# Cross keys projected with channels on partitions, two batch rows at a time

### What does this kernel compute?

```python
x = x + self_attention(layernorm(x))
# cross attention, with ctx (8, 128, 512):
q = heads(layernorm(x) @ Wq)            # 32 heads of 128
k = heads(ctx @ Wk)                     # 8 heads of 128
v = heads(ctx @ Wv)
k = k * cos[pos] + rotate_half(k) * sin[pos]
q = q * cos[pos] + rotate_half(q) * sin[pos]
x = x + softmax(mask(q @ k.T / sqrt(128))) @ v @ Wo
x = x + router_mix(layernorm(x))        # x*(1 + sum of top 8 weights) + weights @ expert_bias
```

### What does the change do?

The cross keys are projected with the weights as the stationary operand, for two batch rows (256 tokens) at a time, so that the result has channels on partitions. The rotation tables are turned and copied in rows 0, 1, 3 and 5, where they were turned in the last row, and keys are rotated with them on VectorE; GpSimd's sum writes the tile that is stored. Row 0 of the self-attention stage holds all keys of rows 0 and 1, row 1 all their values; later pairs of rows hold values and keys in turn. The key weights are loaded and split by columns. GpSimd splits weights 3, 6, 8 and 10 (3, 5 and 7 before), three of them between slots of row 0. GpSimd normalises ahead of its key sum in the later rows, as well. In the tail, signals are given by row, and some turns and logits are made earlier.

```diff
+        def cross_part(r, place):
+            is_key = (r % 2 == 0) if r < 2 else (r % 2 == 0) == (place >= 2)
+            if r < 2:
+                return is_key, place
...
-        POOL_W = (3, 5, 7)
+        POOL_W = (3, 6, 8, 10)
...
-            def cross_key_sum(r, i):
-                pool.wait_ge(kxab_done, ONE + 2 * r + i + 1)
-                pool.wait_ge(kxT_ps, ONE + 2 * r)
-                nc.gpsimd.tensor_tensor(kxr[:, i], kxa[:], kxb[:], ALU.add).then_inc(kxr_ready, 1)
+            def cross_key_sum(r, place):
+                is_key, n = cross_part(r, place)
+                if is_key:
+                    pool.wait_ge(kxab_done, ONE + n + 1)
+                    if n >= 2:
+                        pool.wait_ge(k_stored[n % 2], 16 * (n // 2))
+                    nc.gpsimd.tensor_tensor(kxT[:, n % 2], kxa, kxb, ALU.add).then_inc(kxT_ready, 1)
...
+                    if r == 0 and u in (1, 3, 6):
+                        split_pool(POOL_W[1 + (1, 3, 6).index(u):][:1])
...
-            def take_kxT(r, i):
-                act.wait_ge(kxT_ps, ONE + 2 * r + i + 1)
-                wait_for_split(act, 5)
-                act.wait_ge(kv_stored, STORE_ONE + 32 * r)
-                nc.scalar.copy(kxT[:, 4 * i:4 * i + 4, :], bank[5 + i][:].rearrange("p (g t) -> p g t", g=4))\
-                    .then_inc(kxT_ready, 1)
...
                 for b in range(*BATCHES[k]):
-                    last = nc.scalar.activation(X[:, b, :], X[:, b, :], ACT.Identity, bias=offset[:, b:b + 1],
-                                                scale=factor[:, b:b + 1])
-                last.then_inc(own_done, 1)
+                    nc.scalar.activation(X[:, b, :], X[:, b, :], ACT.Identity, bias=offset[:, b:b + 1],
+                                         scale=factor[:, b:b + 1]).then_inc(own_done, 1)
...
             router_exponentials(2)
+            add_own(1)
             copy_weights(2)
-            add_own(1)
             add_own(2)
...
-            def rotate_kx(r, i):
-                dve.wait_ge(kx_ps, ONE + 2 * r + i + 1)
-                dve.wait_ge(kxr_ready, ONE + 2 * r + i)
-                if r:
-                    dve.wait_ge(gathered, 16 * r)
-                tab = row(rope_x, r)
-                rotate(kxa[:], kxb[:], bank[5 + i][:], 4, XD, tab[:, 0:128], tab[:, 192:256], tab[:, 128:192])\
-                    .then_inc(kxab_done, 1)
+            def rotate_kx(r, place):
+                is_key, n = cross_part(r, place)
+                if not is_key:
+                    return
+                dve.wait_ge(kx_ps, ONE + n + 1)
+                dve.wait_ge(kxT_ready, ONE + n)
+                dve.wait_ge(tab_ready, n // 4 + 1)
+                t = slice((n // 4) * 2 * P, (n // 4 + 1) * 2 * P)
+                lo, hi = slice(0, XD // 2), slice(XD // 2, XD)
+                v, a, b_ = (x.rearrange("p (g t) -> p g t", g=2) for x in (part_bank(r, place)[:], kxa, kxb))
+                cos, sin = (x[:, t].unsqueeze(1).to_broadcast([P, 2, 2 * P]) for x in (cosT, sinT))
+                nc.vector.tensor_tensor(a, v, cos, ALU.mult)
+                nc.vector.tensor_tensor(b_[lo], v[hi], sin[hi], ALU.mult)
+                nc.vector.tensor_tensor(b_[hi], v[lo], sin[lo], ALU.mult).then_inc(kxab_done, 1)
...
-            def make_kx(r, i, part=range(EC)):
...
-                n = slice(i * 512, (i + 1) * 512)
-                last = product3(bank[5 + i][:], [(cxT_h[:, c, :], cxT_l[:, c, :], wk2_h[:, c, n], wk2_l[:, c, n])
-                                                 for c in part], first=(part[0] == 0), final=(part[-1] == EC - 1))
+            def make_kx(n, ps, halves):
+                p, j = n // 4, n % 4
+                if p == 0:
+                    wait_for_split(pe, SELF_W + j + 1)
+                pe.wait_ge(cxT_ls, ONE + 2 * p + 2)
+                for half in halves:
+                    d = slice((2 * j + half) * XD, (2 * j + half + 1) * XD)
+                    last = product3(ps[:, half * 2 * P:(half + 1) * 2 * P],
+                                    [(wk2_h[:, c, d], wk2_l[:, c, d], cxT_h[:, c, :], cxT_l[:, c, :])
+                                     for c in range(EC)])
...
-            def turn_kx(r, i):
-                pe.wait_ge(kxr_ready, ONE + 2 * r + i + 1)
-                transpose_chunks(bank[5 + i], kxr[:, i]).then_inc(kxT_ps, 1)
...
             cross_output(NG - 1, 1, NB - 1)
             turn_weights(0)
-            turn_sum(6)
+            logits(2, (5,))
             turn_sum(7)
-            logits(2, (5, 6, 7))
+            logits(2, (6, 7))
```

More of the change, by code:

```diff
@@ L57, in decoder @@
         X = keep("X", [P, NB, E])
-        rope_x = keep("rope_x", [P, NB, 4 * 64])
+        rope_t = keep("rope_t", [P, 2, 2 * XD])
+        table = keep("table", [P, 2, NB * P])
+        cosT, sinT = table[:, 0, :], table[:, 1, :]
         mean_var = keep("mean_var", [P, NB, 2])
@@ L108, in decoder @@
         vs = one("vs", [P, P])
[L109 to L112, removed]
+        kxab = one("kxab", [P, 2, 4 * P])
+        kxa, kxb = kxab[:, 0], kxab[:, 1]
+        cxT_l = one("cxT_l", [P, EC, 2 * P], F32R)
+        kxT = one("kxT", [P, 2, 4 * P])
         vx = one("vx", [P, NG * XD])
@@ L132, in decoder @@
         xn2 = two("xn2", [P, 2, E])
-        table = two("table", [P, 2, NB * P])
-        cosT, sinT = table[:, 0, :], table[:, 1, :]
+        two("unused_here", [P, 2, NB * P])
         k_g = two("k_g", [P, 2, NB * P])
@@ L295, in wait_for_split, with wait_for_stores, read_keys @@
                 engine.wait_ge(pool_weight_l, by_pool)
+        def wait_for_stores(engine):
+            for half in range(2):
+                engine.wait_ge(k_stored[half], 16 * NB)
+            engine.wait_ge(v_stored, 16 * NB)
         def loaded(k):
             return places[k].rearrange("p i n -> p (i n)").rearrange("p (c n) -> p c n", c=weights1[k][3])
+        def read_keys(engine, r, part, e, done):
+            a = part * PART + e * SD
+            engine.dma_start(as_read(k_stack[a:a + SD, r % 2, :, e * P:(e + 1) * P]),
+                             k_split[K_PARTS[part]].rearrange("(c e d) t -> e d c t", e=2, d=SD)[e])\
+                .then_inc(done, 16)
         block = whole.enter_context(nc.Block())
@@ L343, in stack_keys @@
                 sp.wait_ge(s_ready, ONE + max(r - 1, 0) * NU)
-                for part, of in enumerate(K_PARTS):
+                for part in range(3) if r else range(2, 3):
                     for e in range(2):
[L346 to L349, removed]
+                        read_keys(sp, r, part, e, k_stack_in)
             def stack_queries(r, i):
@@ L407, in _ @@
             wait_for_split(sp, SELF_W)
-            for k in range(KEY_W + 2, VALUE_W):
-                load_weights(k)
-            for b in (3, 4, 5):
+            load_weights(VALUE_W - 2)
+            for b in range(3, NB):
                 load_row(b)
+            load_context(2)
             wait_for_split(sp, KEY_W)
             load_output_weights()
-            load_context(1)
             stacks_read(1)
@@ L419, in _ @@
             stack_queries(1, 0)
[L420 to L424, removed]
+            store_keys(0)
+            store_keys(1)
+            wait_for_split(sp, VALUE_W - 3)
+            load_weights(VALUE_W - 1)
             stack_queries(1, 1)
-            store_keys(0)
-            store_values(0)
+            store_keys(2)
+            store_keys(3)
             for r in range(1, NB - 1):
-                load_context(r + 1)
+                odd = r % 2 == 1
+                if r > 2:
+                    if odd:
+                        store_keys(2 * r - 1)
+                    else:
+                        store_values(r - 1)
+                elif r == 2:
+                    store_values(1)
                 stacks_read(r + 1)
@@ L434, in _ @@
                 stack_queries(r + 1, 0)
+                if odd and r > 1:
+                    store_keys(2 * r)
                 stack_queries(r + 1, 1)
-                store_keys(r)
-                store_values(r)
-            store_keys(NB - 1)
+                if r == 1:
+                    store_values(0)
+                    wait_for_split(sp, VALUE_W)
+                    for u in range(RING):
+                        cross_weights(0, u)
+                elif odd:
+                    store_keys(2 * r + 1)
+                else:
+                    store_values(r)
+                    store_keys(2 * r)
+                if r + 2 < NB:
+                    load_context(r + 2)
+            store_keys(2 * NB - 3)
+            store_keys(2 * NB - 2)
+            store_keys(2 * NB - 1)
             store_values(NB - 1)
-            sp.wait_ge(kv_stored, STORE_ONE + 32 * NB)
+            wait_for_stores(sp)
             sp.dma_start(k_g[:, 0, :], k_dram[0]).then_inc(kv_in, 16)
@@ L545, in _ @@
             query_sum(0)
-            split_pool(POOL_W)
+            split_pool(POOL_W[0:1])
+            pool.wait_ge(stack_zero, 2)
```

(180 more changed lines are left out.)

174 lines of the change are left out of this document (89 added, 85 removed).

### What does the profiler show before the change?

The page is one execution under the profiler, slowest core; times in us unless marked ns, Lnnn a source line. Parts: engine busy times, 40 slices in busy tenths (PEclk is TensorE's granted clock), DMA queues, the critical chain, the costliest instruction groups (busy, mean ns, idle before and its releaser), DMA issues.

```text
span 792.6 us, 14874 instructions
## 1 busy us (share of the span) xinstructions
PE 757.4 (96%) x4436; PEld 623.4 (79%) x4436; DVE 538.9 (68%) x1961; ACT 440.9 (56%) x1481; POOL 386.8 (49%) x450
## 2 busy tenths in 40 slices
PE   6879999999999989999999999999999999999997
PEld 5657777877877767888888888888888888888874
DVE  5856665665576477776777777677676677677765
ACT  4668767767787844443443543544544444444556
POOL 5653544544544547545445455455455454463411
PEclk9989999999999999999999999999999999999999
DMA  8871332333332143113113013012012012100002
GB/s 305 215 215 57 120 98 92 117 104 94 117 104 81 57 130 120 37 32 94 30 38 93 28 41 94 28 41 93 27 41 91 30 41 83 38 14 2 16 1 106
DMA packets 64701, 62.73 MB, mean 79 GB/s; under 512 B 4688, under 2 KB 50912, under 8 KB 64624
## 3 DMA queue, kind: packets, MB, share of 16 engines
q1 hardware_dynamic: 63856, 59.62, 24.3%
q0 software_dynamic: 768, 2.18, 0.8%
HBM read 46.06 MB, written 15.73 MB: 78 GB/s over the span
## 4 chain that ended last, share of the span: by engine, by line
PE 81%; ACT 7%; DVE 6%; issue 3%; POOL 1%; DMA 1%; ACTq 0%; DVEq 0%; SPq 0%; POOLq 0%
PE bank L1361 11%; PE bank L1363 11%; PE bank L1362 11%; PE bank L1705 7%; PE bank L1701 7%; PE bank L1702 7%; PE bank L1639 7%; PE bank L1369 6%; ACT exps L672 4%; PE bank L1479 3%; PE bank L1349 2%; PE bank L1734 2%; PE bank L1731 2%; PE bank L1732 2%; PE bank L1470 2%
## 5 line engine op out<-in xcount | busy, mean ns | idle before, releaser
L506 POOL TENSOR_TENSOR probs<-exps,rsums 128x256 f32<-128x256 f32 x256 | 163.8, 654 | 153.1 <-DVE rsums L997 147.1
L672 ACT ACTIVATE exps<-neg_scores,neg_max 128x128 f32<-128x128 f32 x512 | 199.3, 394 | 24.2 <-DVE neg_max L989 21.8
L904 ACT CAST pT_h<-bank 128x512 fp32r<-128x512 f32 x64 | 37.4, 585 | 137.5 <-PE bank L1369 137.5
L1361 PE MATMUL bank<-xn2T_l,wq_h 128*128 128x512 f32 x256 | 106.0, 414 | 0.9 <-POOL wq_l L563 0.7
L908 ACT CAST oT_h<-bank 128x512 fp32r<-128x512 f32 x64 | 37.6, 587 | 114.0 <-PE bank L1734 114.0
L1701 PE MATMUL bank<-wo_l,oT_h 128*128 128x512 f32 x256 | 100.4, 392 | 0.0
L1363 PE MATMUL bank<-xn2T_h,wq_l 128*128 128x512 f32 x256 | 100.3, 392 | 0.0
L1362 PE MATMUL bank<-xn2T_h,wq_h 128*128 128x512 f32 x256 | 99.9, 390 | 0.0
L1702 PE MATMUL bank<-wo_h,oT_h 128*128 128x512 f32 x256 | 99.7, 389 | 0.0
L672 ACT ACTIVATION_READ_ACCUMULATOR exps<-neg_scores,neg_max 128x1 f32 x512 | 97.4, 190 | 0.0
L563 POOL TENSOR_TENSOR wq_l<-ring,wq_h 128x512 fp32r<-128x512 f32 x32 | 41.3, 1291 | 96.4 <-ACT wq_h L831 96.4
(11 more groups left out here) (180 smaller groups left out, 1667.5 us busy)
## 6 DMA issues: line engine op xcount, KB each, us to landing
ring<-in_L_xattn_Wq SPq DMA_DIRECT2D x32, 256.0 KB, 2.8
ring<-in_L_xattn_Wo SPq DMA_DIRECT2D x32, 256.0 KB, 2.6
q_stack<-q_split SPq DMA_DIRECT2D x48, 128.0 KB, 2.5
k_cross<-kxT SPq DMA_DIRECT2D x8, 512.0 KB, 3.2
v_cross<-vx SPq DMA_DIRECT2D x8, 512.0 KB, 2.9
k_g<-k_cross SPq DMA_DIRECT2D x8, 512.0 KB, 3.7
v_in<-v_cross SPq DMA_DIRECT2D x8, 512.0 KB, 5.5
X<-in_x SPq DMA_DIRECT2D x8, 256.0 KB, 7.3
```

The lines of the kernel that those rows point to most:

```text
L506: nc.gpsimd.tensor_tensor(probs[:, i, h], exps[:, i, h], rsums[:, i, h].unsqueeze(2).to_broadcast([P, UH // 2, P]), ALU.mult)\
L672: last = nc.scalar.activation(exps[:, i, h, :], neg_scores[:, i, h, :], ACT.Exp, bias=neg_max[:, i, h:h + 1], scale=-1.0, accum_out=sums[: ...
L1361: nc.tensor.matmul(ps, a_h, b_l, start=(first and t == 0), stop=False)
```

### How long did it take before?

| | before |
|---|---|
| median of 3 runs | 795.03 us (794.74 to 796.24) |
| profiled execution: time, span | 794.92 us, 792.6 us |
| busy: TensorE matmul, its weight load | 757.4 us (96%), 623.4 us |
| busy: VectorE, ScalarE, GpSimd | 538.9, 440.9, 386.8 us |
| TensorE busy, 0 to 20, 20 to 40 us | 12.91, 15.79 us |
| VectorE, GpSimd busy, 20 to 40 us | 16.45, 12.99 us |
| longest single wait of TensorE for the rotated key sum, in row 0 | 4.8 us |
| one VectorE multiply of 128x512 from PSUM (rotation of queries) | 0.691 us |
| rotation of a half of a row's keys: full multiply, each of two halves | 0.68, 0.33 us |

### What happened to the run time?

Run time went up by 3.2%.

The changed kernel takes 820.22 us (median of 4 runs, 817.40 to 822.75) against 795.32 us (794.74 to 796.24) of the kernel before: a ratio of 1.0315, with a 95% interval of 1.0297 to 1.0333. It was made slower by 3%, not faster by 1.4%.

The account below looks back on a forecast made before the run. TensorE was taken to bound the kernel where the change acts, busy 29.51 of 30.00 us in a middle row. The terms summed as -7.0 +0.5 -2 -2.5 = -11 us, so 784 us, range 778 to 790.

Parts of the forecast that it names:

- Keys no longer turned, 7.0 us of TensorE's time saved in rows where it is full: Self-attention rows: 16 groups of four key transposes, 0.44 us each, leave TensorE, 7.0 us saved.
- Half as wide matmuls, twice as many, cost at most 0.1 us a row, 0.5 us in all: Key projection: twice as many matmuls of half the width add about 0.1 us a row at most, 0.5 us in all.
- The two stretches that priced it: TensorE chain, 124.54 to 127.75 and 128.76 to 132.01: same 6,656 columns, different matmul widths, 3.21 and 3.25 us.
- The table turns only move: Turns of the rotation tables: they only move; no cost was counted for them.
- Row 0 gains 2 us, because the wait for the key sum goes and only some engine work is added: Start: a 4.8 us TensorE wait goes, row 0 gets four long rotations and GpSimd weight splits; gain 2 us.
- VectorE has slack for the longer rotations in the middle rows: Middle rows: rotations grow from about 1.35 to 2.05 us each, 11 us in all; VectorE is busy 18.48 of 30 us.
- The forecast's way to the other side: Row 0: VectorE and GpSimd set the pace, softmax lags some 16 us, TensorE idles at lower clock, 800 us; slower: 0.07.
- The end gains 2.5 us: Tail: signals by row and the earlier batch give 2 us, logits made earlier 0.5 us.

### Why was the prediction wrong?

The forecast was 784 us, 11 us faster; the kernel got 25 us slower.

The main cause is transfers that are issued too late, nearly all of them in SyncE's queue. SyncE takes its list in order, and the change put a wait near the head: the load of the output weights waits for two weight splits that the change moved between the softmax steps of row 0, one on GpSimd (through at 48.1 us) and one on VectorE (through at 50.5 us). Before, both had started by 25.0 us. SyncE issued nothing from 31.6 to 50.5 us, and row 1's keys and queries, the cross-key stores and the last value weights all came late behind it. TensorE stood 8.25 us for the query stack (row 1's queries, laid out for the scores) and ScalarE 11.1 us for the weights. Moving that one wait behind row 1's stacks, with no other edit, brought the kernel to 811.8 us; issuing the table gathers and one store of values earlier as well brought 803.8; leaving out the late weight load besides brought 798.9. That is 21.3 of the 25 us; against the kernel before, run beside each, the ratio fell from 1.0315 to 1.0045. The converse holds too: a wait planted ahead of the same load in the kernel before cost it 4.7 us. No run moved one of the two splits back by itself.

The Trainium skill, "Perfetto Trace Analysis", section "DMA Instruction — HWDGE (DVE, Sync)", says that a DMA instruction waits for its semaphores on the issuing sequencer, which is free for the next one only after the descriptors are made. The trace agrees: SyncE's next transfer behind the one at 31.15 us starts at 50.49.

Step by step:

- *Keys no longer turned, 7.0 us of TensorE's time saved in rows where it is full.* The transposes did go, but the rows did not get shorter. With the output weights, the tables and the values issued at better times, a pair of middle rows takes 60.98 us, against 60.24 before. The transposes cost about 0.8 us a row by their starts (what follows the two groups of one row starts 0.42 and 0.35 us behind them), 6.2 us in all. In their place stand new waits (3.8 us from 120 to 220 us against 1.4, about half of it for the low part of a row's turned input, up to 0.9 us at a time), the table turns (0.5 us in three rows) and the narrower matmuls. The saving was real work taken off a full engine, and still it did not arrive: this step failed too. That the waits came because the order had hidden them before is a reading; no run tested it.
- *Half as wide matmuls, twice as many, cost at most 0.1 us a row, 0.5 us in all.* Right in kind, about half of the size. The two stretches that priced it, 3.21 and 3.25 us, differ by six wide matmuls turned into twelve; a row turns 24, so they gave 4 times 0.04 us, 0.16 us a row and 1.3 in all. In the timeline of TensorE in the changed kernel (start, length, what), the starts of three 512-wide and three 256-wide matmuls, and the long wait:

```profile
24.21 0.39 PE L1418 MATMUL bank<-wq_h,xnT_l 128*128 128x512 f32 x1
24.44 0.40 PE L1416 MATMUL bank<-wq_l,xnT_h 128*128 128x512 f32 x1
24.67 0.39 PE L1417 MATMUL bank<-wq_h,xnT_h 128*128 128x512 f32 x1
...
29.85 0.28 PE L1417 MATMUL bank<-cxT_h,wk_h 128*128 128x256 f32 x1
29.97 0.28 PE L1418 MATMUL bank<-cxT_h,wk_l 128*128 128x256 f32 x1
30.09 0.28 PE L1416 MATMUL bank<-cxT_l,wk_h 128*128 128x256 f32 x1
...
67.87 0.77 PE L1556 MATMUL bank<-k_stack,q_stack 128*128 128x256 f32 x2 [8.25 <-DMA q_stack<-q_split]
```

  The wide ones start 0.23 us apart, the narrow ones 0.12 (24 of them, from 29.73 on, take 2.85 us; 12 wide ones take 2.76). For the 48 of a row that is 0.2 us. The lengths in the rows overlap; only the starts price them.
- *The table turns only move.* They moved from the last row, where tables lay gathered long before, into rows where TensorE came to the first of them before the gather had landed: 3.6 us of waiting in row 1, and 1.6 and 1.5 us in rows 3 and 5.
- *Row 0 gains 2 us, because the wait for the key sum goes and only some engine work is added.* This is the step that missed the main cause: that wait did go, and row 0's attention came 14.7 us later. The prediction weighed engines against engines there and did not follow the queue of transfers, though the kernel had the wait for the key weights ahead of row 1's keys, and the diff put one of those weights among GpSimd's splits between slots.
- *VectorE has slack for the longer rotations in the middle rows.* Right as an average: it is busy 19.1 to 20.2 of some 30 us. But 3.1 of TensorE's 3.8 us of waits there are for results of VectorE. In the kernel with the output weights loaded later and tables and values issued earlier, one of them comes about so: scores, last part of a key rotation, mask of the scores, low part of the turned input, TensorE.

```profile
126.05 0.40 PE L1557 MATMUL bank<-k_stack,q_stack 128*128 128x256 f32 x2
126.64 0.68 DVE L1113 TENSOR_TENSOR kxab<-bank,table 64x512 f32<-64x512 f32 x1
127.50 0.27 DVE L1038 CUSTOM_DVE_ANT_0 neg_scores<-bank,causal 128x128 f32<-128x128 f32 x1
...
130.24 0.69 DVE L1061 TENSOR_TENSOR xnT_l<-bank,xnT_h 128x512 fp32r<-128x512 f32 x1 [0.30 <-ACT xnT_h L744]
131.08 0.47 PE L1417 MATMUL bank<-wq_l,xnT_h 128*128 128x512 f32 x1 [0.88 <-DVE xnT_l L1061]
```

  The mask starts only when the rotation is through, a microsecond after its scores. In the next row, where no rotation stands right ahead of this mask, TensorE's wait is 0.27 us. So the rotation seems to be on the path in that slot; no run took it out of the middle rows. In row 0 the slack was not there: with the rotations and GpSimd's splits of row 0 made light, 5.5 us more went, from 798.9 to 793.5 us. The forecast's way to the other side, 800 us because VectorE and GpSimd set row 0's pace, named this smaller part; it did not name the queue.
- *The end gains 2.5 us.* Close to right: from ScalarE's last copy of the cross-attention's output to VectorE's last instruction, 20.0 us before (770.1 to 790.1) became 17.9 (796.9 to 814.8).

### What carries over to other kernels?

A queue that one engine issues in order is a resource like an engine: when a change moves a producer later, go down the queue from the wait on it and ask for each entry behind it when its reader will come. A staging place borrowed from a tile that must be loaded later ties that load to the last user of the place. And work taken from a full engine is worth its time only if the waits that it covered stay covered; price the order that is left, not the work that goes.

### What did the runs show of the hardware?

The clock made the gaps dearer. After TensorE's 8.25 us of idle time its granted clock was 0.83 over 60 to 90 us, where the kernel before ran at 1.00; the records know two levels, 1.2 and 2.4 GHz, so this is a mixture: 0.50 from 64 to 72 us, where the work behind the wait begins, and 1.00 from 74 us on. At the lower level narrow matmuls start about 0.21 us apart (39.85, 40.06, 40.28 us) instead of 0.12. The Trainium skill, "TensorE: Matmul & The Clock Gate", section "HAM oscillation — how this bites in real kernels", describes the same: a wait for DMA throttles the clock, and the work behind it starts at half rate. The trace agrees, with 0.83 in that stretch.

The end of a span can be 2 us longer with the same work in it. From the start of VectorE's last instruction to the end of the span it took 3.3 us in the changed kernel (814.01 to 817.3) and 3.2 in the kernel before, but 5.0 to 5.4 us in all four kernels whose load of the output weights was moved behind row 1's stacks. With weights, tables and values issued at other times the chain ended at 802.0 us so:

```profile
796.59 0.75 DVE X L1334
```

The last large stores to HBM do not fill that time: from 800 to 802 us only 13 GB/s are moved. In the last 5 us of each of these four, and of none of the others, there is one transfer of instructions; from 797 to 799 us of this kernel (packets, MB, share):

```profile
q8 instruction: 1, 0.02, 5.9%
```

Whether that transfer holds the end was not tried. About 2 us of these four profiled times thus lie at the end and not in the rows. The times of the changed kernels scatter by up to 6 us (791.84 to 798.15 in ten runs of one), those of the kernel before by about 2.
